# Attention turns of a mixture-of-experts block: VectorE's and ScalarE's order of work around the score maximum, the context copy and the routing picks

## What was changed

Five things are moved in the attention stage. The copy of q and k out of bank B goes from VectorE to ScalarE, where it stands behind the copy of vo. VectorE's root stands behind the maximum in every turn. The context copy stands between the residual addition and its statistics. The pick stands behind the residual addition (picks of fewer than four) or behind the logits' copy (picks of four). TensorE forms the ranks of a pick of four in the next turn, behind its convolution.

```diff
--- before.py
+++ after.py
@@ -863,6 +863,11 @@
                     a.activation(SS[:, :].rearrange("p (h s) -> p h s", s=P), mask_heads[:, :, :], ACT.Copy
                                  ).then_inc(t["exp"], 1)
 
+                def queries(p):
+                    a.wait_ge(t["conv"], 2 * p + 1)
+                    a.activation(qk[p % 2], B[:, 0:2 * P], ACT.Identity, bias=convb_sb[:, 0:1], scale=1.0
+                                 ).then_inc(t["qk"], 1)
+
                 def turned_pair(p):
                     a.wait_ge(t["xT"], 2 * p + 2)
                     a.activation(pair_of_rows(xT_hi, p), two_turned(), ACT.Copy).then_inc(t["xT_hi"], 2)
@@ -880,6 +885,7 @@
                                          scale=arstd[:, q:q + 1]).then_inc(t["normed"], 1)
                         if p == 0:
                             turned_pair(0)
+                            queries(0)
 
                 def turned(i):
                     if i == 0:
@@ -907,6 +913,8 @@
                     if there(i - 1):
                         a.wait_ge(t["vo"], i)
                         a.activation(vo[:, (u - 1) % 2, :], F[:, :], ACT.Copy).then_inc(t["vo_sb"], 1)
+                    if qk_pair(i) is not None:
+                        queries(qk_pair(i))
                     if there(i - POST):
                         b = i - POST
                         a.wait_ge(t["hrT"], b + 1)
@@ -1493,15 +1501,9 @@
                     sums(2, 1, 0)
                     turned_low(-2)
                     sums(3, 1, 1)
-                    queries(0)
                     root_of(moments[:, 1, :, :], 4, 2)
                     sums(4, 1, 0)
                     evict(-1)
-
-                def queries(p):
-                    v.wait_ge(t["conv"], 2 * p + 1)
-                    v.tensor_tensor(qk[p % 2], B[:, 0:2 * P],
-                                    convb_sb[:, 0:1].to_broadcast([P, 2 * P]), ALU.add).then_inc(t["qk"], 1)
 
                 def root(i):
                     root_of(moments[:, (i - 1) % 2, :, :], i - FIRST_RSTD + 1, 1)
@@ -1520,10 +1522,17 @@
                     v.scalar_tensor_tensor(out=shift[:, :], in0=m[:, :, 0], scalar=-1.0, in1=arstd[:, :],
                                            op0=ALU.mult, op1=ALU.mult).then_inc(t["rstd"], more)
 
+                def context(b):
+                    v.wait_ge(t["mha"], b + 1)
+                    v.tensor_tensor(mhaT[:, :], F[:, 0:P], mha_bias[:, 0:1].to_broadcast([P, P]), ALU.add
+                                    ).then_inc(t["mhaT"], 1)
+
                 def add_context(i):
                     b, u = i - 2, i % GROUP
                     v.wait_ge(t["out"], b + 1)
                     st.did(v.tensor_tensor(x_tile(b), x_tile(b), G[:, 0:D], ALU.add))
+                    if there(i - 1):
+                        context(i - 1)
                     st.wait()
                     v.sem_inc(t["res"], 1)
                     st.did(v.bn_stats(astats[:, 1, :], x_tile(b)))
@@ -1533,35 +1542,32 @@
 
                 def turn(i):
                     u = i % GROUP
-                    if qk_pair(i) is not None:
-                        queries(qk_pair(i))
-                    if i > 0 and (there(i + COMBINE - 1) or there(i - 3)):
+                    if i >= TILES and there(i - 3):
                         root(i)
                     if there(i):
                         v.wait_ge(t["scores"], i + 1)
                         v.tensor_reduce(nmax[:, u % 2, :], SS[:, :].rearrange("p (h s) -> p h s", s=P), AX.X, ALU.max,
                                         negate=True).then_inc(t["max"], 1)
-                    if i == 0:
+                    if there(i):
                         root(i)
                     if v_pair(i) is not None:
                         v.wait_ge(t["vhi"], v_pair(i) + 1)
                         v.tensor_tensor(vst_lo[:, :, :].rearrange("p b n -> p (b n)"), B[:, 2 * P:4 * P],
                                         vst_hi[:, :, :].rearrange("p b n -> p (b n)").bitcast(F32), ALU.subtract
                                         ).then_inc(t["qkv"], 1)
-                    if i in PICKS and i <= TILES:
-                        if PICKS[i][1] < 4:
-                            compare(*PICKS[i])
-                        pick(*PICKS[i])
                     if placed(i, False):
                         place(*placed(i, False))
                     if there(i - 2):
                         add_context(i)
+                    if i in PICKS and i <= TILES and PICKS[i][1] < 4:
+                        compare(*PICKS[i])
+                        pick(*PICKS[i])
                     if there(i - POST):
                         copy_logits(i - POST)
-                    if there(i - 1):
-                        v.wait_ge(t["mha"], i)
-                        v.tensor_tensor(mhaT[:, :], F[:, 0:P], mha_bias[:, 0:1].to_broadcast([P, P]), ALU.add
-                                        ).then_inc(t["mhaT"], 1)
+                    if i in PICKS and i <= TILES and PICKS[i][1] == 4:
+                        pick(*PICKS[i])
+                    if there(i - 1) and not there(i - 2):
+                        context(i - 1)
                     if there(i + 3):
                         turned_low(i)
                     if there(i + COMBINE):
@@ -1931,6 +1937,8 @@
                         convolve_qk(qk_pair(i))
                     if i > 0 and v_pair(i) is not None:
                         convolve_v(v_pair(i))
+                    if i - 1 in PICKS and PICKS[i - 1][1] == 4:
+                        ranks(i - 1)
                     if there(i):
                         if i == 0:
                             for half in range(2):
@@ -2011,7 +2019,7 @@
                         for n, (part, weights) in enumerate(((vst_hi, wvo_hi), (vst_hi, wvo_lo), (vst_lo, wvo_hi))):
                             x = pe.matmul(F[:, :], part[:, u % 2, :], weights[:, :], start=(n == 0), stop=(n == 2))
                         x.then_inc(t["vo"], 1)
-                    if i in PICKS and i < TAIL_TURN:
+                    if i in PICKS and i < TAIL_TURN and PICKS[i][1] < 4:
                         ranks(i)
 
                 def ranks(i):
```

## The program it belongs to

```python
def attention(x):                      # x: layer-normed, N=2, T=2048, D=256
    xp = jnp.pad(x, ((0, 0), (2, 0), (0, 0)))
    qkv = conv(xp, conv_w) + conv_b    # 3 taps, 256 -> 3*64
    q, k, v = jnp.split(qkv, 3, axis=-1)          # then blocks of 128 tokens
    qh = einsum('bsd,dhk->bshk', q, wq) + bq      # 8 heads of 64; kh, vh alike
    attn = softmax(where(causal, einsum('bqhk,bshk->bhqs', qh * scale, kh), -1e9))
    out = einsum('bqhk,hko->bqo', einsum('bhqs,bshk->bqhk', attn, vh), wo) + bo
    return out @ proj_w + proj_b

def ffn(x):                            # 8 experts, the top 2 of a softmax router
    vals, idx = top_k(softmax(x @ router_w.T), 2); vals /= vals.sum(-1)
    # sum over the chosen experts of  w * (silu(gate) * up) @ down

x = x + 0.5 * ffn(layernorm(x))
x = x + attention(layernorm(x))
x = x + 0.5 * ffn(layernorm(x))
```

## The kernel as it stood

| | before |
|---|---|
| measured time, median of 3 | 740.58 us (737.89 to 741.24) |
| the profiled execution's own time | 739.12 us |
| span of that execution | 737.4 us |
| TensorE matmul busy | 659.7 us (89%) |
| VectorE busy | 523.5 us (71%) |
| ScalarE busy | 490.6 us (67%) |
| GpSimd busy | 370.8 us (50%) |
| VectorE in the attention stage, 280 to 300 us | 15.04 of 20 us |
| TensorE in the same stretch | 19.14 of 20 us |
| copy of q and k on VectorE (L1503), median of 16 | 0.424 us |
| maximum of the scores (L1542), median of 32 | 1.219 us |

### One profiled run, no edit

The page is one execution under the profiler, slowest core; times in us unless marked ns, Lnnn a source line. Parts: engine busy times, 40 slices in busy tenths (PEclk is TensorE's granted clock), DMA queues, the critical chain, the costliest instruction groups (busy, mean ns, idle before and its releaser), DMA issues. The chain is left out here.

```text
span 737.4 us, 18880 instructions
## 1 busy us (share of the span) xinstructions
PE 659.7 (89%) x5169; PEld 585.3 (79%) x5169; DVE 523.5 (71%) x1829; ACT 490.6 (67%) x1702; POOL 370.8 (50%) x418
## 2 busy tenths in 40 slices
PE   3999799999998699998998989989778999999764
PEld 3986699999996478887777878777468999999743
DVE  6588566666666567778878787878868777777553
ACT  4775566666665278887878778778645666666543
POOL 4200644444442655666877878572746444444500
PEclk9999899999999899999999999999979999999968
DMA  9940344544442311111222222110334643444199
GB/s 307 310 141 1 97 144 143 146 135 129 130 122 79 93 52 44 38 48 56 77 68 73 64 67 67 37 66 9 102 94 140 185 131 122 124 126 127 58 335 349
DMA packets 60424, 85.50 MB, mean 116 GB/s; under 512 B 10032, under 2 KB 46387, under 8 KB 60340
## 3 DMA queue, kind: packets, MB, share of 16 engines
q1 hardware_dynamic: 47332, 49.73, 21.9%
q0 software_dynamic: 13008, 34.69, 14.9%
HBM read 45.77 MB, written 37.44 MB: 113 GB/s over the span
## 5 line engine op out<-in xcount | busy, mean ns | idle before, releaser
L1811 PE MATMUL CC<-w_hi,turned_parts 128*128 x568 | 174.5, 349 | 1.0 <-DVE turned_parts L1336 1.0
L725 POOL DMA_INDIRECT shared<-h_rows,tok_i x71 | 70.0, 986 | 117.0 <-DVE tok_i L1243 43.0
L1811 PEld LDWEIGHTS CC<-w_hi,turned_parts 128*128 128x128 f32 x568 | 104.7, 191 | 1.6 <-issue 1.6
L742 POOL DMA_INDIRECT y_rows<-shared,y_dest x71 | 69.9, 985 | 70.9 <-DVE y_dest L1349 55.8
L818 ACT ACTIVATE shared<-CC 128x176 f32<-128x176 f32 x142 | 45.1, 317 | 75.6 <-PE CC L1811 75.6
L1811 PE MATMUL CC<-w_lo,turned_parts 128*128 x284 | 92.7, 327 | 0.0
L934 ACT ACTIVATE pr<-SS,nmax 128x128 f32<-128x128 f32 x256 | 90.3, 402 | 0.0
L1330 DVE TENSOR_TENSOR shared<-shared,CC 128x176 f32<-128x176 f32 x142 | 47.9, 337 | 49.0 <-ACT shared L818 44.5
L758 POOL TENSOR_TENSOR pr<-pr,prec 128x1024 f32<-128x1024 f32 x31 | 58.9, 1901 | 46.3 <-DVE prec L1572 45.7
L766 POOL DMA_INDIRECT yg<-y_rows,slot_i x64 | 62.6, 978 | 34.5 <-DMA y_rows<-shared 15.5
L789 POOL DMA_INDIRECT h_regions<-h_store,dest x64 | 64.3, 1004 | 29.8 <-issue 16.4
(11 more groups left out here) (376 smaller groups left out, 2087.7 us busy)
## 6 DMA issues: line engine op xcount, KB each, us to landing
yg<-h_regions SPq DMA_DIRECT2D x71, 129.0 KB
y_rows<-shared SPq DMA_DIRECT2D x71, 128.0 KB, 1.7
w_lo<-y_rows SPq DMA_DIRECT2D x9, 512.0 KB, 8.1
x_sb<-in_x_dram SPq DMA_DIRECT2D x8, 512.0 KB, 8.4
out_dram<-x_sb SPq DMA_DIRECT2D x16, 256.0 KB, 5.9
w_hi<-y_rows SPq DMA_DIRECT2D x7, 512.0 KB, 11.8
w_lo<-in_gupT_dram SPq DMA_DIRECT2D x2, 1408.0 KB, 12.0
shared<-tile_oh SPq DMA_DIRECT2D x32, 64.0 KB
```

The lines of the kernel that those rows point to most:

```text
L725: pool.indirect_dma_start(out=rows[:, s % RING, 0:D], out_offset=None, in_=h_dram[:, :], in_offset=bass.IndirectOffsetOnAxis(ap=tok_i[:, s ...
L742: pool.indirect_dma_start(out=y_dram[0:TOPK * TOKENS, :], out_offset=bass.IndirectOffsetOnAxis(ap=y_dest[:, s:s + 1], axis=0), in_=y_sb[:, ...
L1811: i = pe.matmul(CC[:, 512 * (u % 2):512 * (u % 2) + GU], rows_part[:, u % 2, c * P:(c + 1) * P], weights, start=(n == 1), stop=(n == 3 * DC))
```

## Timing with the edit

Run time went up by 1.2%.

| | before | after |
|---|---|---|
| median | 739.68 us (10 runs) | 747.12 us (10 runs) |
| ratio to before | | 1.0118, interval 1.0084 to 1.0152 |
| span of the profiled execution | 737.4 us | 748.5 us |
| first to last maximum of the scores (31 turns) | 259.62 to 521.97: 262.35 us | 258.39 to 528.73: 270.34 us |
| the same, of one turn | 8.46 us | 8.72 us |

The account below looks back on a forecast made before the run. The prediction took TensorE as busiest in the attention stage but no clean bound, chained to VectorE, ScalarE and GpSimd. 8 us gained less 4 us given back made 740.6 into about 736.5 us, range 727 to 746 us.

Parts of the forecast that it names:

- TensorE's waits in front of the value product go, and 8 us of them are gained: Attention stage, 280 to 520 us: of TensorE's 13.5 us wait before the value product, 8 us counted as removed.
- What is given back is 0.4 us in over half the turns, 4 us: Ordinary turns: VectorE stands some 0.5 us for the context sum, the reciprocal comes up to 0.4 us later; 4 us or so lost.
- The copy ahead of the pick gains about 1 us in each of the six pick turns: Turns picking four blocks: context copy before the pick starts the value product earlier, TensorE gaining about 1 us in each of six.
- The sum: Whole kernel: 8 us gained less 4 us given back, a gain of 4 us, 740.6 to about 736.5 us.
- The root fills VectorE's wait for the residual sum: VectorE's list: the root behind the maximum fills its 10.9 us wait for the residual sum, being needed a turn later.
- ScalarE copies q and k while it waits for the transposes: Every second turn: the q and k projections leave VectorE, 0.42 us each; ScalarE can do them while waiting for transposes.
- The rival: VectorE already in step with TensorE: added 0.4 us falls in nearly all turns, 746 us; slower by over 0.5% given 0.25.

## Review

### Why the prediction was wrong

The main cause: the context copy was put one instruction too early in VectorE's in-order list, between the residual addition and its statistics, where TensorE is still forming the context sum. VectorE stood there for 15.5 us, in 26 turns, from 280 to 520 us, with ready work behind it. With the copy alone moved back behind the logits' copy the kernel took 737.5 us instead of 747.1 us (ratio to the kernel before 0.9993 instead of 1.0118). With the copy moved by a single instruction, behind the 0.42 us of statistics, it took 737.7 us (0.9984). What came later behind the wait is seen at the next scores: TensorE stood 10.7 us in front of them for VectorE's copy of the heads, and 6.0 and 5.2 us in these two runs.

The prediction was 736.5 us, 727 to 746 us: 8 us gained by TensorE's waits, 4 us given back by VectorE's new one. Measured was a loss of 7.4 us by the medians (739.7 to 747.1 us), 1.2% by the ratio. Both terms failed: without the early copy the rest of the change gained 0.5 to 1.3 us (ratios 0.9982 to 0.9993, all with intervals that hold 1), and the early copy cost about 9 us instead of 4 us. Point by point:

- **TensorE's waits in front of the value product go, and 8 us of them are gained.** The first half held: 13.5 us of wait went to nothing. The gain was the first step that failed: a wait of TensorE was counted as time of the kernel. In the changed kernel other waits stand in its place: 10.7 us in front of the scores for VectorE's copy of the heads (none was listed before), 8.8 us in front of the convolution, 8.1 instead of 3.4 us in front of the transposes. TensorE and VectorE close a ring: scores, maximum, VectorE's list, copy of the heads, next scores. The clearest sign is in the six turns with a pick of four, in each of which TensorE had stood 1.1 to 1.5 us. With the root and the context copy put back and the pick still late, these waits fell to 0.2 us or less, yet of the five that ran at full clock in both kernels three took 8.84 to 8.91 us against 8.87 to 8.91 us before, and the last two took 0.66 us longer; only the turn ahead of each got shorter (from 8.9 to 8.6 us in the first four). The run that moved the copy by one instruction left 1.2 of the 13.5 us and shortened the stretch from the first to the last maximum by 3.7 us (262.4 to 258.6 us, one execution each), but the stretch from there to the first expert matmul grew by 2.1 us, and the whole kernel's ratio was 0.9984 (0.9962 to 1.0006). The Trainium skill's page Perfetto Trace Analysis, section Optimization Strategy, says to find the gaps on the engine that is being optimised and make what blocks them come sooner. That closed the gap here; the runs show that this, with all else that was left of the change, was worth less than half a percent of the kernel's time (intervals down to 0.9955).
- **What is given back is 0.4 us in over half the turns, 4 us.** The mechanism was named rightly, and so was the size in one turn (0.5 us; measured 0.61 us in the turn shown, 0.46 us of it at the reciprocal). The number of turns was too small: 26 turns stood, 15.5 us in all, and with the copy behind the logits' copy the stretch from the first to the last maximum shrank from 270.3 to 260.3 us. So about two thirds of the wait came out as time here. In the kernel before, with the early copy as its only change, it was less: 11.0 us of wait, and 3.1 us more for the same stretch.
- **The copy ahead of the pick gains about 1 us in each of the six pick turns.** Where the pick stayed ahead of the copy, the five such turns that ran at full clock gained 0.07 us on average (8.67 to 8.60 us). In the change the pick was moved behind the copy, so VectorE reached the copy before the sum ended, and these turns lost 0.49 us instead. The two parts were priced apart, and they work against each other: the early copy alone cost 0.57% in the kernel before, and about 1.2% on top of the other moves. The turn that had been read for this price was also no ordinary one: it took 10.15 us at a granted clock of 0.83, where the next longest of the six took 8.91 us.
- **The sum.** The figures for single turns do not add up to its terms: six turns of 1 us and some twenty of 0.2 to 0.4 us are 10 to 14 us, not 8, and 0.4 us in over half of 31 turns is over 6 us, not 4.
- **The root fills VectorE's wait for the residual sum.** Only in part: with the root behind the maximum as the one change to the kernel before, that wait fell from 10.9 to 7.3 us, and the kernel was slower by 0.33% (0.10 to 0.55), which the prediction had put at nothing. In the changed kernel, putting the root back changed nothing that can be told from noise (1.0140 against 1.0118, intervals that overlap). The 20.1 us that VectorE now stands in front of the maximum look alarming in the list of waits and are mostly slack: with the context copy put back the wait is 22.9 us, and the kernel is as fast as before.
- **ScalarE copies q and k while it waits for the transposes.** It held as far as the profile shows: the copies take 0.47 us each there, and ScalarE's wait for the transposes fell from 26.0 to 17.3 us, to 22.6 us where the context copy was put back. No run isolates its price.
- **The rival**, that VectorE is already in step with TensorE, so that the 0.4 us falls in nearly every turn and eats the gain, at 746 us, is close to what happened. Its evidence was in the row that showed VectorE standing 10.9 us for the residual sum: VectorE came early to that result, and so it came early to the context sum too, which ends later in the turn.

What stays open: in the profiled executions the first expert matmul starts 16.9 us after the last maximum before and 20.1 us after the change, so 3 us of the loss lie behind the turns measured above. TensorE's two waits of 1.47 and 3.75 us in front of the ranks of the last small picks, against none and 2.07 us, lie in this stretch. With the context copy put back it is still 19.1 us. No run put the small picks back alone.

### What to carry to other kernels

In an in-order list, place a copy that waits for another engine where its input is just complete: one instruction early, and the engine stands with ready work behind it; here 0.42 us of independent work in front of the copy was worth 1.3% (1.0118 to 0.9984). Before counting an idle row of the busiest engine as gain, follow its ring once round and ask which engine's list closes it; here what was removed from one row came back in others. And price moves together: here the late pick set when VectorE arrived at the context sum.

### What the hardware showed that was not expected

Small VectorE instructions stretched while GpSimd's normalisation of a row tile ran. From the timeline of the kernel before:

```profile
365.58 0.56 POOL L776 TENSOR_SCALAR shared<-x_sb,arstd,shift 128x256 f32<-128x256 f32 x1
365.66 0.50 DVE L1399 TENSOR_TENSOR h_store<-y_row,zeros 128x4 f32<-128x4 f32 x1
366.08 0.17 DVE L1400 TENSOR_REDUCE pick<-oh 128x4 f32<-128x32 f32 x1
366.12 0.55 POOL L782 TENSOR_SCALAR h_store<-x_sb,arstd,shift 128x256 f32<-128x256 f32 x1
366.29 0.42 DVE L1401 TENSOR_TENSOR rank<-pick,erank 128x32 f32<-128x32 f32 x1
```

An addition of 4 columns (L1399) took 0.50 us, until 366.16 us, GpSimd's instruction ending at 366.14 us; the median of this line is 0.162 us. The comparison of 32 columns (L1401) took 0.42 us until 366.71 us, GpSimd's end being 366.67 us; its median is 0.191 us. The reduction between them (L1400), with one input, took its usual 0.17 us. In the changed kernel the pick stands later, away from these two; the longest addition of this line is 0.166 us, and the pick shown takes 1.63 us (370.59 to 372.22 us) instead of 2.21 us (365.66 to 367.87 us). The Trainium skill's page SBUF — State Buffer, section SBUF: two separate sides, says that a VectorE instruction with two SBUF inputs and a GpSimd instruction that reads SBUF exclude each other for the whole instruction; the trace agrees, in that both stretched instructions read two SBUF tiles and end with GpSimd's. The same section says that the one that starts first gets through, and one row does not fit this as it stands: in the kernel before, another addition with two SBUF inputs (L1433) starts at 375.27 us, 0.15 us ahead of GpSimd's instruction, and still takes 0.73 us instead of 0.17 us, until GpSimd's has ended (375.98 us).
